# A vision tower with routed experts: dispatched rows in two buffers, and the scatter placed later in GpSimd's program

**Trace summary.** How to read it: one execution, slowest core, us unless ns; L and a number is a source line. 1 busy time by engine, 2 the same in 40 slices (tenths; PEclk the granted TensorE clock), 3 DMA queues, 4 the chain that set the end, 5 groups by cost and what they waited for, 6 DMA issues and landing times.

```text
span 482.4 us, 6381 instructions
## 1 busy us (share of the span) xinstructions
PE 340.8 (71%) x1788; PEld 272.0 (56%) x1789; DVE 281.2 (58%) x883; ACT 124.1 (26%) x254; POOL 121.9 (25%) x145
## 2 busy tenths in 40 slices
PE   0969696839894796975647450846489988888870
PEld 0757463628683674754535350533189977777750
DVE  3077558777797857878848762035036555554540
ACT  1012117400680104911028200110033432323200
POOL 7020022011302083110540126003303333233232
PEclk9987595958995598975759656575889999999986
DMA  8799941000790020031100002001223333433322
GB/s 278 273 332 335 336 144 47 1 1 1 320 422 31 2 46 6 2 113 38 29 23 0 4 24 52 0 12 29 49 56 60 63 55 56 66 48 62 44 24 31
DMA packets 29266, 42.38 MB, mean 88 GB/s; under 512 B 5965, under 2 KB 26490, under 8 KB 28602
## 3 DMA queue, kind: packets, MB, share of 16 engines
q1 hardware_dynamic: 20038, 33.84, 21.2%
q0 software_dynamic: 7968, 5.92, 8.8%
q10 hardware_dynamic: 1236, 2.33, 1.4%
HBM read 22.17 MB, written 19.86 MB: 87 GB/s over the span
## 4 chain that ended last, share of the span: by engine, by line
PE 31%; DVE 25%; DMA 24%; issue 8%; POOL 7%; ACT 2%; POOLq 1%; ACTq 0%; SPq 0%; DVEq 0%
DMA out_rows<-front,yrow 20%; POOL dispatched L471 6%; PE psA L548 5%; PE psA L584 5%; DVE vmax L1167 4%; PE psB L699 2%; DMA dispatched<-xs,slotu 2%; PE psB L707 2%; DMA mw<-in_posr 2%; PE psB L731 2%; PE psB L537 2%; PE psB L653 1%; DVE v L1177 1%; DVE lnst L1007 1%; PE psB L631 1%
## 5 line engine op out<-in xcount | busy, mean ns | idle before, releaser
L486 POOL DMA_INDIRECT out_rows<-front,yrow x26 | 40.8, 1570 | 94.8 <-DMA out_rows<-front,yrow 69.9
L784 PE MATMUL psA<-mw,hpad 128*128 x208 | 52.7, 398 | 13.4 <-DVE hpad L1336 13.3
L775 PEld LDWEIGHTS psB<-xT,v 128*128 128x128 f32 x416 | 51.6, 196 | 2.8 <-ACT xT L953 1.6
L775 PE MATMUL psB<-xT,v 128*128 128x128 f32 x416 | 52.1, 280 | 0.9 <-ACT xT L953 0.9
L784 PEld LDWEIGHTS psA<-mw,hpad 128*128 128x128 f32 x208 | 38.4, 194 | 22.1 <-issue 17.6
L471 POOL DMA_INDIRECT dispatched<-xs,slotu x24 | 33.0, 1377 | 51.2 <-DVE slotu L1282 45.1
L548 PE MATMUL psA<-tokw,front 128*111 128x256 f32 (+1 forms) x144 | 33.9, 397 | 11.8 <-DMA mw<-in_posr 11.8
L548 PEld LDWEIGHTS psA<-tokw,front 128*111 128x111 f32 (+1 forms) x144 | 25.2, 176 | 19.3 <-issue 11.4
L1336 DVE TENSOR_SCALAR hpad<-psB,mb 128x128 f32<-128x128 f32 x104 | 29.3, 344 | 5.5 <-PE psB L775 4.6
L949 ACT ACTIVATE v<-mw 128x1024 f32 x26 | 27.5, 1057 | 18.3 <-issue 18.3
L423 POOL TENSOR_SCALAR lnv<-lnmv 111x3 f32<-111x3 f32 x16 | 3.8, 239 | 110.5 <-DVE lnmv L1010 110.4
(11 more groups left out here) (230 smaller groups left out, 677.7 us busy)
## 6 DMA issues: line engine op xcount, KB each, us to landing
dispatched<-padrow SPq DMA_DIRECT2D x5, 2470.0 KB, 21.4
mw<-in_mw SPq DMA_DIRECT2D x2, 4096.0 KB, 18.2
front<-in_pat SPq DMA_DIRECT2D x4, 888.0 KB, 5.0
front<-dispatched SPq DMA_DIRECT2D x26, 130.0 KB, 2.1
mw<-in_w1f SPq DMA_DIRECT2D x1, 1024.0 KB, 9.3
mw<-in_w2f SPq DMA_DIRECT2D x1, 1024.0 KB, 10.5
front<-in_mb SPq DMA_DIRECT2D x1, 1024.0 KB, 5.5
out_rows<-hall SPq DMA_DIRECT2D x4, 222.0 KB
```

Of the source, the lines that this page charges most:

```text
L486: p.indirect_dma_start(out=out, out_offset=bass.IndirectOffsetOnAxis(ap=yrow[:, q:q + 1], axis=0), in_=yb[:, j, :], in_offset=None, comput ...
L775: ins = mm(psB[:, j, f * 128:(f + 1) * 128], w1s[:, j, c, f * 128:(f + 1) * 128], xbT[:, j, c, :], start=(c == 0), stop=(c == DC - 1))
L784: ins = mm(psA[:, 2 + j, 0:D], hTe[:, j, f, :], mw2[:, bass.ds(e, 1), f, :], start=(f == 0), stop=(f == FFC - 1))
```

**Old kernel.**

| | before |
|---|---|
| median of 3 runs | 484.61 us (483.04 to 484.62) |
| profiled execution, its own time | 484.19 us |
| its span | 482.4 us |
| busy PE / DVE / ACT / POOL | 340.8 / 281.2 / 124.1 / 121.9 us |
| chain that ended last: PE / DVE / DMA / issue / POOL | 31% / 25% / 24% / 8% / 7% |
| scatters (L471) | 24, 33.0 us busy, mean 1377 ns; 4.4 us (median) from issue to landing |
| scatters, first start in periods 3, 4, 5, 6 | 169.61, 232.84, 287.69, 333.14 us |
| first load of a dispatched block | 347.96 us |

**Reference program.**

```python
h = tok(x)                      # 36 patch rows + 1 class row per image, 37 x 256
h = h + attn0(layernorm(h))     # segments of 4 rows, 8 heads
h = h + ffn0(layernorm(h))      # rows quantised, ternary weights, 256 -> 1024, conv over 3 rows, silu, -> 256
h = h + attn1(layernorm(h))     # causal, one head
h = h + moe(layernorm(h))       # below

def moe(x):                     # 8 experts, top 2
    logits = xf @ Wr + br
    topk_w, topk_idx = top_k(logits, 2)
    gate = softmax(topk_w) spread over the experts chosen
    h = relu(einsum('th,ehf->etf', xf, W1) + b1)
    y = einsum('etf,efh->eth', h, W2) + b2
    return einsum('te,eth->th', gate, y)
```

**Change tried.**

`xs` and the indices `slotu` become two buffers each, chosen by the parity of the group, with a semaphore `dispatched` for each. The steps `c_slot` and `c_slot2` move in ORDER from their place around `a_tok` to behind `a_ln`. `c_ln3` of group g waits for the scatter of group g - 2 in place of that of g - 1.

```diff
-         "c_slot:3 a_tok:0 c_slot2:3 a_tok2:0 s_bias:0 b_ln2:1 c_st3:2 b_norm2:1 c_ln3:2 s_fuse:0 b_q:1 "
-         "a_ln:0 c_cols3:2 b_f1a:1 a_norm:0 c_yv:2 a_cols:0 s_tern:0 b_f1b:1 c_v:2 b_f1c:1 a_proj:0 "
+         "a_tok:0 a_tok2:0 s_bias:0 b_ln2:1 c_st3:2 b_norm2:1 c_ln3:2 s_fuse:0 b_q:1 "
+         "a_ln:0 c_slot:3 c_slot2:3 c_cols3:2 b_f1a:1 a_norm:0 c_yv:2 a_cols:0 s_tern:0 b_f1b:1 c_v:2 b_f1c:1 a_proj:0 "
...
-        xs = sb("xs", [PT, NT, DW])
+        xs2 = [sb(f"xs{n}", [PT, NT, DW]) for n in range(2)]
...
-        slotu = sb("slotu", [PT, 2, NT], U32)
+        slotu = [sb(f"slotu{n}", [PT, 2, NT], U32) for n in range(2)]
...
+        dispatched = [sem(f"dispatched{n}") for n in range(2)]
...
-            sp.wait_ge(dispatched, 16 * 2 * G * NT)
+            for j in range(2):
+                sp.wait_ge(dispatched[j], 16 * 2 * NT * (G // 2))
...
-                dispatch(0)
+                dispatch(g, 0)
...
-            def dispatch(k):
+            def dispatch(g, k):
                 for i in range(NT):
                     n = ROWS[i]
-                    p.indirect_dma_start(out=disp, out_offset=bass.IndirectOffsetOnAxis(ap=slotu[0:n, k, i:i + 1], axis=0),
-                                         in_=xs[0:n, i, :], in_offset=None).then_inc(dispatched, 16)
+                    p.indirect_dma_start(out=disp, out_offset=bass.IndirectOffsetOnAxis(ap=slotu[g % 2][0:n, k, i:i + 1], axis=0),
+                                         in_=xs2[g % 2][0:n, i, :], in_offset=None).then_inc(dispatched[g % 2], 16)
...
-            for t in (hA, xnB, am2, mx3, rs3, lgt, xs, lnmv[0], lnmv[1], lnmv[2]):
+            for t in (hA, xnB, am2, mx3, rs3, lgt, xs2[0], xs2[1], lnmv[0], lnmv[1], lnmv[2]):
...
             def c_ln3(g):
-                if g:
+                if g > 1:
 
-                    dve.wait_ge(dispatched, 16 * 2 * NT * g)
-                normalise(g, lambda i: row(g, i), xs[:, :, 0:D], 2, "rstd3", "xn3")
+                    dve.wait_ge(dispatched[g % 2], 16 * 2 * NT * (g // 2))
+                normalise(g, lambda i: row(g, i), xs2[g % 2][:, :, 0:D], 2, "rstd3", "xn3")
```

More of the change, by code:

```diff
@@ L244, in vit_tower @@
         sg = {k: Signal(sem(k), n) for k, n in (per | per_block).items()}
-        dispatched, pads, plan = (sem(n) for n in ("dispatched", "pads", "plan"))
+        pads, plan = (sem(n) for n in ("pads", "plan"))
+        dispatched = [sem(f"dispatched{n}") for n in range(2)]
         x_loaded = [sem(f"x_loaded{n}") for n in range(XBUF)]
@@ L462, in c_slot @@
                     pool.wait_ge(pads, 16 * PADS)
-                dispatch(0)
+                dispatch(g, 0)
             def c_slot2(g):
-                dispatch(1)
-            def dispatch(k):
+                dispatch(g, 1)
+            def dispatch(g, k):
                 for i in range(NT):
                     n = ROWS[i]
-                    p.indirect_dma_start(out=disp, out_offset=bass.IndirectOffsetOnAxis(ap=slotu[0:n, k, i:i + 1], axis=0),
-                                         in_=xs[0:n, i, :], in_offset=None).then_inc(dispatched, 16)
+                    p.indirect_dma_start(out=disp, out_offset=bass.IndirectOffsetOnAxis(ap=slotu[g % 2][0:n, k, i:i + 1], axis=0),
+                                         in_=xs2[g % 2][0:n, i, :], in_offset=None).then_inc(dispatched[g % 2], 16)
             in_order(a_ln, b_ln2, b_q, b_amax, c_ln3, c_ln4, c_slot, c_slot2)
-            pool.wait_ge(dispatched, 16 * 2 * NT * G)
+            for j in range(2):
+                pool.wait_ge(dispatched[j], 16 * 2 * NT * (G // 2))
             pool.wait_ge(residual, 16 * (2 * G + 1))
@@ L692, in c_cols3 @@
                 pe.wait_ge(biases, 2)
-                to_columns(xs, psB, "xn3", g, "xT3_ps", 2)
+                to_columns(xs2[g % 2], psB, "xn3", g, "xT3_ps", 2)
             def c_yv(g):
@@ L735, in c_cols4 @@
                 need(pe, "h3", g)
-                to_columns(xs, psB, "xn4", g, "xT4_ps", 2)
+                to_columns(xs2[g % 2], psB, "xn4", g, "xT4_ps", 2)
             def c_rt(g):
@@ L1227, in c_ln4 @@
             def c_ln4(g):
-                normalise(g, lambda i: row(g, i), xs[:, :, 0:D], 2, "rstd4", "xn4")
+                normalise(g, lambda i: row(g, i), xs2[g % 2][:, :, 0:D], 2, "rstd4", "xn4")
             def c_rt(g):
@@ L1250, in c_rt @@
                 need(dve, "rt", g, 4)
-                d.tensor_scalar(xs[:, :, D], tid[:], float(g * T), None, ALU.add)
-                d.tensor_copy(xs[:, :, D + 1], topf[:, :, 0])
+                d.tensor_scalar(xs2[g % 2][:, :, D], tid[:], float(g * T), None, ALU.add)
+                d.tensor_copy(xs2[g % 2][:, :, D + 1], topf[:, :, 0])
                 for k in range(2):
@@ L1268, in c_rank @@
                 need(dve, "rt", g, 8)
-                inc(d.tensor_copy(xs[:, :, D + 2], gd[:]), "rt")
-                inc(d.tensor_tensor(xs[:, :, D + 3], gd[:], ge[:], ALU.mult), "rt")
+                inc(d.tensor_copy(xs2[g % 2][:, :, D + 2], gd[:]), "rt")
+                inc(d.tensor_tensor(xs2[g % 2][:, :, D + 3], gd[:], ge[:], ALU.mult), "rt")
                 need(dve, "rank_mm", g)
@@ L1281, in c_rank @@
                 need(dve, "rt", g, 14)
-                inc(d.tensor_copy(slotu[:], slotf[:]), "rt")
+                inc(d.tensor_copy(slotu[g % 2][:], slotf[:]), "rt")
             in_order(s_bias, s_tern, a_ln, a_norm, a_prod, a_soft, a_pv, a_pv2, a_out, b_ln2, b_norm2, b_q, b_f1a, b_f1b, b_f1c,
```

**Outcome.** Run time went down by 3.5%.

The changed kernel takes 465.45 us (median of 4 runs, 465.15 to 467.96), the kernel before 483.83 us in the runs beside it (480.3 to 484.62). The ratio is 0.9645, 95% interval 0.9585 to 0.9705: 17.2 us by the ratio, 18.4 us by the medians. Forecast were 470.0 us and a range of 465.5 to 474.5; the median lies at its lower edge, 0.05 us outside. Against the 484.61 us that the forecast set out from, the ratio gives 467.4 us, inside the range.

What follows compares the result with a forecast made beforehand. Up to 333 us the pipeline was taken as bound by dependences between engines. Waits of 2.7 + 3.2 + 7.3 = 13.2 us plus 1.4 us for the clock gave 484.6 - 14.6 = 470.0 us, range 465.5 to 474.5.

Steps and rivals of the forecast that it cites:

- The moved scatters were to cost nothing: Periods 3, 4 and 5: the moved scatters fall where GpSimd idles, about 191 to 201, 245 to 255 and 294 to 304 us.
- Period 4, forecast 3.2 us: Wait for GpSimd's deviation behind the scatters: without patch matmuls on TensorE, 239.25 (plus 0.2) to 242.6 us comes back.
- Period 5, forecast 7.3 us: VectorE waits until 301.0 us for rows to land from one buffer; with two it starts near 293.7.
- Period 3, forecast 2.7 us: GpSimd turns to the aggregates 3.7 us late; only TensorE's 2.7 us idle before its next transposes comes back.
- The clock in period 5, forecast as a third of 4.4 us: Matmuls of lines 699 and 707 behind the long wait: clock may stay up, worth up to 4.4 us, 1.4 counted.
- the terms with rows behind them: Periods 3, 4 and 5, claimed at 2.7 + 3.2 + 7.3 = 13.2 us, without the clock's 1.4.

**Why the prediction was right, and where it fell short.**

**The cause.** The kernel is 3.6% faster (ratio 0.9645, 0.9585 to 0.9705; 483.83 to 465.45 us) because GpSimd works out the newest layer norm's deviation before it issues six scatters of about 1.4 us, and not behind them. This needs both halves of the change. With two buffers and the scatters at their old place the kernel took 483.24 us (ratio 0.9998): in period 5 VectorE's wait for the landing went, and a wait of 6.4 us for GpSimd stood in its place. With one buffer and the scatters moved behind the diagonal matrices it took 511.7 us (one run), since VectorE waited 47.6 us for rows to land. With both buffers, moving the scatters of the first two groups alone gave 11.8 us against the kernel before (ratio 0.9757), those of the third alone 6.2 us (0.9872): together 18.0 us, against 17.2 of the whole change.

**The moved scatters were to cost nothing: right for the time, not quite in the rows.** With the scatters of the first three groups left out the kernel takes 465.17 us, with them 465.45. In period 3 two of the six took 1.51 and 1.88 us on GpSimd in place of 1.36, while the convolution's vector operations stayed at 0.52 us. The Trainium skill, "GPSIMD Engine Reference", section "8. Key points", says that GpSimd shares its interfaces to the on-chip memory with VectorE and contends there with vector instructions that have two inputs in it; the two longer scatters agree with that, while others beside the same two-input operations kept their 1.36 us. The longer ones held nothing up, since the last of the six ended 8.5 us before GpSimd's next work. In period 5 the forecast had them under idle time, but the first began while VectorE normalised: one of those operations took 0.99 us, and without the moved scatters none took over 0.45. Period 5's stretch (between the writes of the scatter indices of groups 2 and 3) is 36.05 us with them and 35.57 without, 0.5 us that the prediction didn't have.

**Period 4, forecast 3.2 us: right.** Between the same VectorE instruction (the row maximum of the quantised layer) in two periods the traces show 3.0 us less than the trace before, 3.5 to 3.7 less than the other traces with those scatters unmoved.

**Period 5, forecast 7.3 us for the vector engine's wait until the rows had landed: right.** The way from the aggregates to the normalised rows fell from 9.17 to 1.70 us, 7.5 us. Against a trace of one buffer whose last matmuls behind the wait were as short (43.03 us, 36.05 with the change) the stretch gained 7.0 us. A scatter's row on GpSimd ends long before its rows have landed: the last one began at 296.08 us, and VectorE was released at 301.0. The Trainium skill, "Perfetto Trace Analysis", section "DMA Instruction — SWDGE (GPSIMD)", says that for such DMAs the profiler's end is the end of the descriptors and not of the data; the traces agree.

**Period 3, forecast 2.7 us: the step that failed.** The prediction took back only the 2.7 us that TensorE stood idle before its transposes. The stretch from one row maximum to the next is 4.3 us shorter than in the trace before, and 5.9 shorter than in three others with the scatters at their old place (64.9 us to 59.0). Two things follow such a gap. The transposes then run at the pace of ScalarE, tile by tile (1.24 us against 0.68). And behind the gap, in the kernel with both buffers and nothing moved, the granted clock was 0.50, the lower level of 1.2 GHz, from 184 to 190 us, so the next groups of matmuls took 1.53, 1.19 and 3.44 us against 0.86, 0.68 and 2.16 at the full clock of the changed kernel. With the idle time that is 2.68 + 0.56 + 2.46 = 5.7 us by rows, next to the 5.9 of the stretch. In the trace before, the clock came back sooner (0.60 from 186 to 190 us, 0.97 from there). The prediction put the low clock at nothing in period 3 without a reason and looked for it in period 5 only.

**The clock in period 5, forecast as a third of 4.4 us: not settled.** The prediction held that behind 4 us of idle time in place of 11 the clock may stay up, for two groups of matmuls. It did not stay up: behind 3.70 us it was 0.50 from 285 to 289 us, and the first group took 3.71 us, against 4.31 before and 2.16 at the full clock. The second took 2.84 us against 5.04. Together the stretch fell by 1.9 us more than the wait. But the kernel before, with nothing but an unused fill added, ran the same 12 matmuls in 2.84 us behind an idle time of 10.8 us, where the trace before had 5.04, and the kernel with one buffer and the scatters behind the diagonal matrices took 2.84 us behind 17.6 us of idle time. Of four traces with the third group's scatters at the old place two had the short form, and the stretch was 2.4 us shorter each time (45.45 to 43.03, and 43.27 to 40.85); of three traces with two buffers in which they stood behind the deviation or were left out all had it. Three draws don't show that the change brings it.

**The rest.** The trace after was 2.2 us ahead before the first scatter of either kernel. Little of that can be the change: of its parts only the fill of the second buffer comes so early, and the added fill alone left the time at 482.66 us (ratio 1.0004, at most 1.3 us by its interval). The traces don't rule out that the fill brings the earlier start and that it is lost again: to the first row maximum it took 88.2 to 89.0 us in five kernels with the fill and 89.80 in a sixth, 90.41 and 89.96 in the two without. The Trainium skill, "TensorE: Matmul & The Clock Gate", section "What's actually happening", says that the throttled level is the default, released by activity, and that the number of slow matmuls at the start differs from run to run of one kernel. No run here counts them for one kernel twice, but the mean granted clock of the kernel before went from 0.796 to 0.810 over 19 executions. So 14.6 us were forecast, 17.2 came (14.3 to 20.1), and the shortfall is mainly period 3's term, 3.2 us too small against three of the four traces. The guess of 1.4 us for the clock in period 5 covered a part of that miss, which was luck: the terms with rows behind them came to 13.2 us. Open is why the second buffer alone, whose stretch in period 5 is 2.2 us shorter, doesn't show in the time (at most 1.4 us by its interval).

**What to carry to other kernels.**

Look in each engine's program for short work that the newest data waits for and that stands behind long issue work nobody waits for, and swap them; where the issued transfer reads a buffer that the newest data will overwrite, the second buffer is the price of the swap, and here it brought nothing measurable alone. Price a gap on TensorE as the idle time, plus the matmuls behind it at the pace of their producer, plus those at the lower clock: here 2.7 us of idle time were worth 5.9 in three traces and 4.3 in a fourth. And compare one stretch over several kernels before a difference of 2 us between two traces is explained.

**What the runs showed of the hardware that was not expected.**

- After 2.68 us of idle time, 1.24 us of transposes and a further 0.96 us idle, TensorE's granted clock was 0.50 for about 6 us while it was busy (184 to 190 us); it was 1.00 during the same work without the first gap. In period 5 of the changed kernel it was 0.50 behind 3.70 us of idle time.
- Behind the wait of period 5 the same 12 matmuls took 2.84 us in some traces and 4.78 or 5.04 in others, and not by the length of the idle time (2.84 us behind 17.6, 10.8 and 8.9 us, 5.04 behind 11.2, 4.78 behind 8.6); the stretch is 2.42 us apart in two pairs of kernels.
- Six scatters begun under the convolution held GpSimd for 1.36 to 1.88 us each in period 3, and for 1.35 to 1.47 in periods 4 and 5.
- One normalisation of a float32 tile on VectorE took 0.99 us beside the first scatter of period 5, against 0.40 to 0.45 elsewhere, in both kernels with that scatter there.
